# The experts' second product over 96 and 96 rows instead of 128 and 64

## The edit

The 192 rows of the second product are cut into 96 and 96 instead of 128 and 64. W2's two tiles and the transposed activations have 96 partitions each. The two transposes of `jturn` take 96 columns each, and ScalarE copies their results with one instruction of 96 x 256 instead of two of 128 x 128 and 64 x 128. W2 is loaded with as many DMAs of as many bytes in all.

```diff
--- before.py
+++ after.py
@@ -17,6 +17,7 @@
 N = B * T
 NT = N // 128
 E, I, G = 16, 192, 4
+IH = I // 2
 NE = E + 1
 TOPK = 4
 
@@ -493,16 +494,16 @@
         xT = nc.alloc_sbuf_tensor_at("xT", [128, 2, 2, 128], F32, offset=ko_at + w_end + 3 * 256 * 4)
         assert w_end + 5 * 256 * 4 <= set2
         A.at = qo_at + w_end
-        W2 = [A("W20", [128, NE, 256], F32)]
+        W2 = [A("W20", [IH, NE, 256], F32)]
         GB = A("GB", [128, 4, 256], F32)
         assert A.at <= ko_at
         A.at = ko_at + w_end + 5 * 256 * 4
-        W2.append(A("W21", [128, NE, 256], F32))
+        W2.append(A("W21", [IH, NE, 256], F32))
         assert A.at <= v_at
         A.at = v_at
         sl = A("sl", [128, 2, I], F32)
         ha = A("ha", [128, 2, I], F32)
-        haT = A("haT", [128, 2, 2, 128], F32)
+        haT = A("haT", [IH, 2, 2, 128], F32)
         yo = A("yo", [128, 2, 256], F32)
         xs = A("xs", [128, XS, 256], F32)
         yg = A("yg", [128, YG, 4, 256], F32)
@@ -1041,8 +1042,9 @@
                         q.wait_ge(s["mx"], o.n("max", 15, 3, 15, 3))
                         q.wait_ge(s["nl"], 64)
                         q.wait_ge(s["cnt_v"], 2)
-                    pe.transpose(PB[:, 4 + k, 0:128], ha[:, k, 0:128], ident[:, :])
-                    pe.transpose(PB[0:64, 4 + k, 128:256], ha[:, k, 128:192], ident[:, :]).then_inc(s["ht"], 1)
+                    for f in (0, 1):
+                        mm = pe.transpose(PB[0:IH, 4 + k, 128 * f:128 * f + 128], ha[:, k, IH * f:IH * f + IH], ident[:, :])
+                    mm.then_inc(s["ht"], 1)
                 elif name == "jdown":
                     (n,) = at
                     k, bank = n % 2, y_bank[n]
@@ -1054,8 +1056,9 @@
                         q.wait_ge(s["yo"], y_free[n])
                     if n == NI[0]:
                         q.wait_ge(s["cnt_v"], 4)
-                    pe.matmul(PB[:, bank, 0:256], haT[:, k, 0, :], W2[0][:, expert(n), :], start=True, stop=False)
-                    pe.matmul(PB[:, bank, 0:256], haT[0:64, k, 1, :], W2[1][0:64, expert(n), :], start=False, stop=True).then_inc(s["dn"], 1)
+                    for f in (0, 1):
+                        mm = pe.matmul(PB[:, bank, 0:256], haT[:, k, f, :], W2[f][:, expert(n), :], start=f == 0, stop=f == 1)
+                    mm.then_inc(s["dn"], 1)
 
         @block.vector
         def _(dve):
@@ -1524,8 +1527,8 @@
                 elif name == "w2":
                     q.wait_ge(s["exp"], 1280)
                     for lo, hi in ((0, 6), (6, 12), (12, NE)):
-                        for half, rows in ((0, 128), (1, 64)):
-                            act.dma_start(W2[half][0:rows, lo:hi], w2[128 * half:128 * half + rows, lo:hi]).then_inc(s["l_ew2"], 16)
+                        for f in (0, 1):
+                            act.dma_start(W2[f][:, lo:hi], w2[IH * f:IH * f + IH, lo:hi]).then_inc(s["l_ew2"], 16)
                 elif name == "jin":
                     (n,) = at
                     k = n % 2
@@ -1548,8 +1551,7 @@
                     q.wait_ge(s["ht"], n + 1)
                     if n >= 2:
                         q.wait_ge(s["dn"], n - 1)
-                    act.activation(haT[:, k, 0, :], PB[:, 4 + k, 0:128], ACT.Copy)
-                    act.activation(haT[0:64, k, 1, :], PB[0:64, 4 + k, 128:256], ACT.Copy).then_inc(s["haT"], 1)
+                    act.activation(haT[:, k], PB[0:IH, 4 + k, 0:256].rearrange("p (f q) -> p f q", f=2), ACT.Copy).then_inc(s["haT"], 1)
 
         @block.gpsimd
         def _(pool):
```

## The program it belongs to

```python
g = jnp.einsum('nh,eih->nei', x, w1)
u = jnp.einsum('nh,eih->nei', x, w3)
hact = jax.nn.silu(g) * u * combine[:, :, None]
y = jnp.einsum('nei,ehi->nh', hact, w2)          # the second product, over i = 192
shared = jnp.einsum('ni,hi->nh', jax.nn.silu(x @ ws1.T) * (x @ ws3.T), ws2)
```

## Baseline

| what | before |
|---|---|
| time, median of 3 | 3429.14 us |
| profiled execution, its time and span | 3427.97 us, span 3426.2 us |
| TensorE / VectorE / ScalarE / GpSimd busy | 92% / 67% / 47% / 38% |
| share of L1032, L1058, L1057, L1044 in the chain, 3228 to 3426 us | 42.6%, 20.2%, 14.2%, 8.4% |
| matmul records of L1057 (two per job), 2280-2330, -2430, -2530, -2630 us | 10, 52, 66, 60 |
| granted TensorE clock in these stretches | 0.83, 0.97, 1.00, 0.97 |

### One profiled run, no edit

The page is one execution under the profiler, slowest core; times in us unless marked ns, Lnnn a source line. Parts: engine busy times, 40 slices in busy tenths (PEclk is TensorE's granted clock), DMA queues, the critical chain, the costliest instruction groups (busy, mean ns, idle before and its releaser), DMA issues.

```text
span 3426.2 us, 50653 instructions
## 1 busy us (share of the span) xinstructions
PE 3166.5 (92%) x17106; PEld 1444.5 (42%) x17108; DVE 2283.2 (67%) x4981; ACT 1620.8 (47%) x2943; POOL 1315.6 (38%) x1684
## 2 busy tenths in 40 slices
PE   7777699999999999899999999989999989999999
PEld 4433133334433344323334333236555545555555
DVE  7888488887788887799987787413552223333387
ACT  3322456665566655556654566753333323333333
POOL 6756112124322135222137577243004763332274
PEclk9998799999999999999999999999999999999999
DMA  5833512222322233121233353243225654444376
GB/s 167 206 94 100 110 32 46 55 64 54 77 51 43 36 74 79 32 54 42 36 97 108 78 146 111 71 135 96 82 88 164 210 186 133 132 131 125 120 236 189
DMA packets 280105, 350.23 MB, mean 102 GB/s; under 512 B 58968, under 2 KB 236776, under 8 KB 279592
## 3 DMA queue, kind: packets, MB, share of 16 engines
q1 hardware_dynamic: 248972, 271.79, 30.0%
q0 software_dynamic: 30208, 71.87, 7.0%
q10 hardware_dynamic: 672, 3.34, 0.4%
HBM read 206.51 MB, written 139.21 MB: 101 GB/s over the span
## 4 chain that ended last, share of the span: by engine, by line
PE 68%; DVE 15%; POOL 7%; issue 4%; DMA 3%; SPq 2%; ACT 1%; POOLq 0%; DVEq 0%; ACTq 0%
PE PB L929 12%; PE PB L970 12%; PE PB L1032 11%; PE PB L951 10%; DVE mx L1331 9%; PE PB L1058 5%; POOL x_slots L1667 4%; PE PB L1057 4%; PE PB L982 3%; PE PB L1044 2%; PE PB L1021 2%; PE PB L900 1%; PE PB L932 1%; DMA KO<-qk_parts 1%; PE PB L1045 1%
## 5 line engine op out<-in xcount | busy, mean ns | idle before, releaser
L1331 DVE TENSOR_REDUCE mx<-PB 128x1 f32<-128x512 f32 (+3 forms) x2560 | 1406.9, 602 | 252.5 <-PE PB L932 150.5
L1499 ACT ACTIVATE P<-PB 128x1024 f32<-128x1024 f32 (+3 forms) x1280 | 1100.7, 895 | 772.9 <-PE PB L951 769.7
L929 PE MATMUL PB<-KO,QO 96*128 96x512 bf16 (+3 forms) x2560 | 897.7, 356 | 87.3 <-DVE mx L1331 52.6
L951 PE MATMUL PB<-QO,KO 98*128 98x512 bf16 (+3 forms) x2560 | 819.3, 351 | 15.3 <-DVE PB L1356 11.6
L970 PE MATMUL PB<-P,V 128*17 128x512 f32 (+3 forms) x5120 | 601.0, 542 | 18.4 <-POOL P L1617 18.2
L929 PEld LDWEIGHTS PB<-KO,QO 96*128 96x128 bf16 x2560 | 250.1, 98 | 756.4 <-DVE mx L1331 505.3
L1032 PE MATMUL PB<-W,xT 128*128 (+1 forms) x1400 | 522.7, 497 | 11.7 <-issue 8.1
L1423 DVE TENSOR_TENSOR ha<-sl,PB 128x192 f32<-128x192 f32 x350 | 123.8, 354 | 472.0 <-ACT sl L1544 470.1
L1617 POOL TENSOR_SCALAR_AFFINE_SELECT P<-P 128x256 f32<-128x256 f32 x512 | 207.3, 414 | 557.4 <-ACT P L1499 552.9
L1680 POOL DMA_INDIRECT yg<-y_slots,sidu x256 | 246.4, 963 | 359.1 <-DVE acc L1415 208.1
L951 PEld LDWEIGHTS PB<-QO,KO 98*128 98x128 bf16 x2560 | 242.6, 99 | 246.5 <-ACT P L1499 92.4
(11 more groups left out here) (162 smaller groups left out, 3222.9 us busy)
## 6 DMA issues: line engine op xcount, KB each, us to landing
xq<-x_slots SPq DMA_DIRECT2D x286, 128.0 KB, 2.3
y_slots<-yo SPq DMA_DIRECT2D x286, 128.0 KB, 1.7
qk_parts<-pt SPq DMA_DIRECT2D x192, 128.0 KB, 2.4
KO<-qk_parts SPq DMA_DIRECT2D x96, 256.0 KB, 4.7
rden<-rden_rows SPq DMA_DIRECT2D x256, 64.0 KB
QO<-qk_parts SPq DMA_DIRECT2D x16, 768.0 KB, 7.8
v_rows<-vst SPq DMA_DIRECT2D x16, 544.0 KB, 3.4
V<-v_rows SPq DMA_DIRECT2D x16, 544.0 KB, 5.8
```

The costliest lines, as they stand in the source:

```text
L929: mm = pe.matmul(PB[:, bank, 0:n], QO[0:96, k3, j, 128 * t:128 * t + 128], KO[0:96, k3, j, 512 * kc:512 * kc + n], start=True, stop=True)
L951: mm = pe.matmul(PB[:, j, 0:n], KO[0:98, k3, j, 128 * kt:128 * kt + 128], QO[0:98, k3, j, q0:q0 + n], start=True, stop=True)
L1331: dve.tensor_reduce(mx[:, j, t, kc:kc + 1], PB[:, u.bank[item], 0:n], AX.X, ALU.max).then_inc(s["mx"], 1)
L1499: act.activation(P[:, pbuf(g, i, p), :, 0:n], PB[:, 2 * p:2 * p + 2, 0:n], ACT.Exp, scale=0.25).then_inc(s["exp"], 1)
```

## A guess before measuring

TensorE was taken to set the expert stages' time, except beside GpSimd's scatters and gathers. Savings of 26, 50 and about 4 us made 80 us together, giving 3350 us, range 3332 to 3380 us.

## Measured

Faster: a run takes 2.0% less time than it did.

The changed kernel takes 3357.51 us (median of 8 runs, 3353.86 to 3360.28) against 3428.36 us before: a ratio of 0.9795, 95% interval 0.9784 to 0.9805. Its profiled execution took 3358.74 us, with a span of 3357.0 us. TensorE's records are busy for 3055.9 us, 110.6 us less than the 3166.5 us of before; the span fell by 69.2 us.

What follows compares the result with a forecast made beforehand.

Steps and rivals of the forecast that it cites:

- the gap as 0.35 us per job: Expert stages, second product and first transpose: 0.20 and 0.15 us are no streaming and go, 2.94 to 2.59 us per job.
- 96 rows would be loaded ahead like 128: Weight loads: 96 rows change nothing in loading ahead, as in the attention stage, where 128 rows follow 0.21 us later.
- GpSimd's scatters would give nothing: From 2627 to 2788 us, 128 scatters run back to back, the second part's jobs wait, and the stretch keeps its length.
- the last stage would give 4 us: Last stage: 128 gathers run without a break and keep their length; only jobs behind the last shrink, about 4 us.
- the second part's 143 jobs: Second part's jobs: each of the 143 saves 0.35 us, 50 us in all.
- The first term: About 94 jobs before the scatters: worth 33 us at most, counted as 26, as VectorE's routing shares that time.
- 80 us were forecast: Whole kernel: 26 us before the scatters, 50 us in the second part and about 4 us in the last stage.
- the forecast's range: Whole kernel's time: 3332 to 3380 us, around a predicted 3350 us.

## Review

### Why the prediction was right

**Reading the gap as 0.35 us per job: right.** It was taken as 0.63 - 0.43 for the 64-row half and 0.26 - 0.11 for the transpose behind it, as both halves stream 256 columns. Those are the steps that changed: the four passes of the second product now take 0.86 us together and the two transposes 0.22 us.

**That 96 rows would be loaded ahead like 128: right.** It was argued from loads of 96 and 128 rows 0.21 us apart in the attention stage, which are loads of bf16; it held for the fp32 loads here, where 96 and 128 rows take turns and a pass takes 0.215 us at either height.

**That GpSimd's scatters would give nothing: right.** The stretch is 160.6 us in both kernels. With 0.34 us of matmuls added to the 113 jobs beside the scatters and in the last stage, 38 us in all, the changed kernel's time rose by 5.8 us only, and the scatters took 160.6 us again. The time won beside the scatters turns into waits of the second product (L1057 before, L1060 after) for VectorE, which copies its results; before and after (us in total, times, longest us):

```profile
PE PB L1057 <- DVE yo L1431: 8.3, 8, 2.8
```

```profile
PE PB L1060 <- DVE yo L1434: 21.3, 12, 4.3
```

**That the last stage would give 4 us: about right in size, only in part for the reason given.** It fell by 2.9 us, from 195.8 to 192.9 us. The forecast had the gathers keep their length and only the jobs behind the last of them shrink. Half came there (32.7 us from the last gather's start to the end became 31.3 us), the other half from the gathers, 163.1 us before and 161.7 us after. Nor did the gathers alone set this stage before: TensorE's lines are 96% of the chain of waits there. Once its 64 jobs were shorter the chain went over to the gathers (44.2% of it). The two limits lay about 3 us apart.

**The term that was mis-sized: the second part's 143 jobs, forecast at 143 x 0.35 = 50 us, gave 42.9 us.** The usual turn of the loop did get 0.345 us shorter, but one turn in eight did not. TensorE's timeline around such a turn, before:

```profile
2915.93 0.38 PE L1021 MATMUL PB<-ident,xq 128*128 128x128 f32 x2
...
2917.88 1.55 PE L1032 MATMUL PB<-W,xT 128*128 x4
2919.26 0.38 PE L1021 MATMUL PB<-ident,xq 128*128 128x128 f32 x2
```

and after:

```profile
2902.42 0.38 PE L1022 MATMUL PB<-ident,xq 128*128 128x128 f32 x2
...
2904.36 1.55 PE L1033 MATMUL PB<-W,xT 128*128 x4 [0.48 <-issue]
2905.75 0.38 PE L1022 MATMUL PB<-ident,xq 128*128 128x128 f32 x2
```

From one `jin` (L1021, L1022) to the next it takes 3.33 us in both, where the usual turn takes 2.94 and 2.59 us. Such turns come 23.92 us apart before and 21.51 us after, that is seven usual turns and this one. TensorE stands ahead of `jgate` (L1032, L1033) for something that the profile does not name ("issue"). The kernel's own text has a candidate at this place: ahead of the `jgate` of every eighth job (`RB` is 8) TensorE loads the numbers of the next eight experts into its registers,

```python
if (p, i) not in regs:
    k = min(RB, NI[p] + 1 - i)
    ...
    pe.load(pe_regs[half:half + k], tile_e[p][0:1, i:i + k])
```

and register instructions are not counted as busy. The 64 shared-expert jobs load no such numbers, and there the list of TensorE's waits has no "issue" ahead of `jgate` in either kernel. No run was made without this load. 18 of the 143 jobs begin with one; the other 125 at 0.345 us make 43 us, which is what came. The stand was in the trace of before and was not in the sum.

**The first term, forecast at 26 us for the jobs before the scatters, came out at 24.3 us, only partly for the reason given.** Some 93 jobs at 0.345 us would save 32 us on TensorE. The longest waits of the kernel before in that stretch:

```profile
PE PB L1057 <- DVE yo L1431: 8.5, 4, 4.7
PE PB L1021 <- DMA xq<-x_slots: 4.9, 1, 4.9
PE PB L1032 <- issue: 4.7, 3, 4.2
```

and of the changed kernel:

```profile
PE PB L1060 <- DVE yo L1434: 10.4, 5, 5.1
PE PB L1033 <- issue: 8.8, 11, 3.8
PE PB L1022 <- DMA xq<-x_slots: 6.4, 1, 6.4
```

They sum to 18.1 and 25.6 us; 32 less the 7.5 us between them is 24.5 us. The forecast put the loss on VectorE, busy with routing; VectorE's wait grew by 1.9 us, and the same "issue" by 4.1 us.

The profiled executions won 69.2 us where 80 us were forecast: of the 10.8 us between, 7.1 us are the second part's jobs, 1.7 us the jobs before the scatters, 1.1 us the last stage and 0.9 us the step from the last scatter to the first job. The measured time lies in the forecast's range.

### What to carry to other kernels

When a contraction of 192 is split, choose two heights that TensorE loads alike: the halves of 96 rows, or even zeros up to 128, were 0.35 us per job faster here than 128 and 64, though they multiply as many rows or more. Of the experts' fp32 products the runs tried the heights 64, 96 and 128; others between 64 and 128 are not shown. In the trace, look for loads of weights held back at each change between 64 and 128 rows, and for equal streaming that takes unequal time in the chain.

Multiply such a saving only by the turns that the engine sets. Here 71 us came of 122 us, as much as some 205 of the 350 jobs would give. The rest went to the jobs beside GpSimd's 128 scatters, to the last stage, where its 128 gathers soon set the time, to the one turn in eight that kept its length, and to waits for VectorE and a DMA.

### What the runs showed of the hardware

The turn with the stand ahead of `jgate` takes about 3.34 us from one `jin` to the next in five kernels whose usual turns differ: 2.94 us before, 2.59 us with 96 and 96 rows, 2.59 us with zeros up to 128 rows, 2.82 us with a 96-row product added and 3.14 us with a 64-row one. So the stand is the larger the shorter the usual turn, and it comes once in eight jobs also where each job has an added product: it goes with the job's number, as the load of the eight registers does, and not with the count of matmuls. That the register load is what takes the time is argued from its place and its period; no run shows it.

A switch to 64 rows and back cost about the same in two places: 0.20 and 0.15 us around the second product before, 0.19 and 0.13 us around the small product of 128 columns that was added.
